# The start of a fused scan kernel: group 0 in one softplus phase and one exp phase, z ahead of the C projections, squares and setup work moved between engines and groups

## What was changed

Group 0 is made in one softplus phase and one exp phase of eight units. In the softplus phase of group 1 ScalarE also makes two squares. VectorE makes six squares of group 0 and four of group 1 (four and six before), GpSimd as many as before. TensorE makes z for ten units ahead of the C projections. The selector tile of 32 x 128 columns is gone: the weights of the bias matmul are now one column of a small tile, read by a broadcast. The ternary weight, the diagonal of Dp and the bias rows, which VectorE made during group 0, are made during groups 1 to 3. The load of Wx stands behind two loads of x, and there are fewer warm-up matmuls.

```diff
-        sel = sb("sel", [P, H, P], BF16)
+        eye = sb("eye", [P, H], BF16)
...
         def on_dve(G):
-            return (1, 2, 3, 5) if G == 0 else (0, 1, 2, 3, 4, 5) if G == 1 else ()
+            return (1, 2, 3, 5, 6, 7) if G == 0 else (0, 1, 2, 3) if G == 1 else ()
...
             load_p(1)
-            sp.dma_start(wx[:, :, :], ...).then_inc(w_in[1], 16)
             for T in (2, 3):
                 sp.dma_start(xe[:, T % 2, :, :], x_rows[:, TT * T:TT * T + TT, :]).then_inc(x_in[T % 2 + 2], 16)
+            sp.dma_start(wx[:, :, :], ...).then_inc(w_in[1], 16)
...
             act.wait_ge(w_in[0], 16)
-            selectors(0)
-            selectors(1).then_inc(setup_a, 1)
+            nc.scalar.activation(eye[:, :], cst[:, C_EYE:C_EYE + H], ACT.Copy).then_inc(setup_a, 1)
...
-            for U in range(0, HG, 4):
-                if U > 0:
-                    nc.scalar.preload_act_table_set("softplus")
-                for j in range(4):
-                    softplus(U + j)
-                nc.scalar.preload_act_table_set("exp_and_others")
-                for j in range(4):
-                    if U + j in (5, 6):
-                        square(U + j + 1)
-                    decay(U + j)
-                if U == 0:
+            for j in range(HG):
+                softplus(j)
+            nc.scalar.preload_act_table_set("exp_and_others")
+            for j in range(HG):
+                decay(j)
+                if j == 3:
                     p_xnt(STEPS, xt_first[STEPS])
                     p_xnt(STEPS + 1, xt_first[STEPS + 1])
...
                 if G == 0:
                     for j in range(HG):
                         softplus(U + j)
+                        if j == 5:
+                            square(U + 4)
+                    square(U + 5)
...
             def setup(G, j):
-                if (G, j) == (0, 0):                      # wstat from ms
+                if (G, j) == (1, 0):
...
-                if (G, j) == (0, 3):                      # ternary weight
+                if (G, j) == (2, 3):
...
-                if (G, j) == (0, 4):
+                if (G, j) == (2, 5):
...
-                if (G, j) == (0, 7):                      # dp_diag, rows_copy, rows_rest
+                if (G, j) == (3, 3):
...
+                if (G, j) == (3, 5):                      # second rows_copy, rows_rest
                     rows_copy()
                     rows_rest(1, rows_bf)
-                if (G, j) == (2, 0):                      # wfn
+                if (G, j) == (3, 7):
...
             pair_low(0)
+            p_norm(4)
             pair_hi(1)
-            p_norm(4)
+            p_norm(5)
             pair_mid(1)
-            p_norm(5)
+            ternary_sum()
             pair_low(1)
-            ternary_sum()
-            for U in (1, 2, 3):
-                square(U)
+            for j in on_dve(0):
+                square(j)
+                if j == 3:
+                    dve.wait_ge(setup_pe, 2)
+                    own(nc.vector.tensor_scalar(wstat[:, 1:2], ms[:, 0:1], 1.0 / (DM * DM), None, ALU.mult))
+                    marks["wstat"] = vs[0]
...
-                    if G == 0 and j == 3:
-                        square(5)
...
-                    if G == 0 and j == 6:
+                    if G == 0 and j == 7:
                         p_low(4, proj_first[4])
                         p_low(5, proj_first[5])
...
             def z_bias(U, c):
-                return nc.tensor.matmul(z_ps[:, U % 2, 512 * c:512 * c + 512], sel[0:K3, U % H, :],
+                return nc.tensor.matmul(z_ps[:, U % 2, 512 * c:512 * c + 512], eye[0:K3, U % H, None].to_broadcast([K3, P]),
...
-            for U in range(4):
+            for U in range(HG):
                 unit_z(U)
...
-            unit_z(4)
-            unit_z(5)
+            unit_z(8)
+            unit_z(9)
+            pe.wait_ge(setup_v, marks["wstat"])
+            for T in (0, 1):
+                project_c(T, c_bank[0][:, STEP * T:STEP * T + STEP])
             pe.wait_ge(xnt_done, STEPS + 2)
-            pe.wait_ge(setup_v, marks["wstat"])
-            for T in range(STEPS):
-                ins = project_c(T, c_bank[T // 2][:, STEP * (T % 2):STEP * (T % 2) + STEP])
+            for T in (2, 3):
+                ins = project_c(T, c_bank[1][:, STEP * (T % 2):STEP * (T % 2) + STEP])
             ins.then_inc(c_first, 1)
-            unit_z(6)
-            unit_z(7)
             for T in (STEPS, STEPS + 1):
                 project_c(T, proj_first[T][:, STEP:2 * STEP])
                 p_db(T, proj_first[T]).then_inc(proj_ready, 1)
-            unit_z(8)
-            unit_z(9)
             take(4, 0, proj_first[4])
             take(5, 0, proj_first[5])
+            for U in range(HG + 2, HG + 6):
+                unit_z(U)
             take(4, 1, proj_first[4])
             take(5, 1, proj_first[5])
-            for U in range(HG + 2, 2 * HG):
-                unit_z(U)
+            unit_z(HG + 6)
+            unit_z(HG + 7)
```

More of the change, by code:

```diff
@@ L227, in _ @@
             load_p(1)
-            sp.dma_start(wx[:, :, :], Wx.rearrange("(c k) n -> k c n", k=P)).then_inc(w_in[1], 16)
             for T in (2, 3):
                 sp.dma_start(xe[:, T % 2, :, :], x_rows[:, TT * T:TT * T + TT, :]).then_inc(x_in[T % 2 + 2], 16)
+            sp.dma_start(wx[:, :, :], Wx.rearrange("(c k) n -> k c n", k=P)).then_inc(w_in[1], 16)
             sp.dma_start(yy[:, :].rearrange("p (c i) -> p c i", c=2), Wf.rearrange("(c o) i -> o c i", o=P)
@@ L329, in _, with softplus, square @@
         def _(act):
-            def softplus(U, n=1):
-                act.wait_ge(z_ready, U + n)
+            def softplus(U):
+                act.wait_ge(z_ready, U + 1)
                 if U >= SLOTS:
[L333 to L337, removed]
+                    act.wait_ge(h_ready, U - SLOTS + 1)
+                nc.scalar.activation(da[:, U % SLOTS, :], z_ps[:, U % 2, :], ACT.Softplus).then_inc(d_ready, 1)
+            def square(U):
                 G, j = U // HG, U % HG
-                act.wait_ge(d_ready, U + n)
+                act.wait_ge(d_ready, U + 1)
                 if G >= 2:
@@ L342, in square @@
                     act.wait_ge(carry_done, carries(G - 2))
-                nc.scalar.activation(hs[:, G % 2, j:j + n, :], da[:, U % SLOTS:U % SLOTS + n, :], ACT.Square
-                                     ).then_inc(b_act, n)
+                nc.scalar.activation(hs[:, G % 2, j, :], da[:, U % SLOTS, :], ACT.Square).then_inc(b_act, 1)
             def decay(U):
@@ L392, in l_tanh_gate @@
                 nc.scalar.activation(gate_l[i], g_ps, ACT.Tanh, scale=0.5).then_inc(l_gate_done, 1)
[L394 to L397, removed]
             nc.scalar.preload_act_table_set("softplus")
@@ L647, in setup @@
             def setup(G, j):
-                if (G, j) == (0, 0):
-                    dve.wait_ge(setup_pe, 2)
-                    own(nc.vector.tensor_scalar(wstat[:, 1:2], ms[:, 0:1], 1.0 / (DM * DM), None, ALU.mult))
-                    marks["wstat"] = vs[0]
+                if (G, j) == (1, 0):
                     own(nc.vector.tensor_scalar(wstat[:, 2:3], wstat[:, 1:2], W_EPS, None, ALU.add))
@@ L704, in _ @@
             p_norm(1)
[L705 to L708, removed]
             dve.wait_ge(w_in[1], 16)
@@ L714, in _ @@
             p_norm(2)
+            dve.wait_ge(w_in[0], 16)
+            for r in range(2):
+                ins = nc.vector.tensor_scalar(less[:, r, :], ident[0:K3, 0:K3], cst[0:K3, C_KEEP + r:C_KEEP + r + 1], None,
+                                              ALU.mult)
+            own(ins)
+            marks["less"] = vs[0]
             p_norm(3)
@@ L787, in _ @@
                 if G == 0:
-                    for U in range(HG, 2 * HG):
-                        if U % HG in on_dve(1):
-                            square(U)
+                    for j in on_dve(1):
+                        square(HG + j)
             TL = GROUPS - STEPS
@@ L934, in pair_take, with warm @@
                                  start=False, stop=True, skip_group_check=True).then_inc(less_ready, 2)
-            def warm(n):
+            def warm(n, fresh):
                 for q in range(n):
-                    nc.tensor.matmul(z_ps[:, 1, P * (q % 8):P * (q % 8) + P], ones[:, :], ones[:, :], start=(q % 4 == 0),
-                                     stop=(q % 4 == 3), skip_group_check=True)
+                    nc.tensor.matmul(z_ps[:, 1, P * (q % 8):P * (q % 8) + P], ones[:, :], ones[:, :],
+                                     start=fresh and q % 4 == 0, stop=True, skip_group_check=True)
             pe.wait_ge(setup_v, marks["ones"])
-            warm(12)
+            warm(12, True)
             pe.wait_ge(w_in[0], 16)
@@ L951, in _ @@
             xt0(0)
-            warm(4)
+            warm(2, False)
             xt0(1)
-            warm(4)
             xt0(2)
@@ L958, in _ @@
             pair_db(0, cd)
+            xt0(3)
```

(32 more changed lines are left out.)

## The computation

```python
xn = layernorm(x)                                   # x: (2, 2048, 256)
ssm = xn @ Wx                                       # B (128), C (128), delta bias (32)
gate = sigmoid(xn @ Wg + bg)
delta = softplus(delta_bias[..., :, None] + B_ssm[..., None, :])      # 32 heads x 128 states
h[t] = exp(delta[t] * A) * h[t-1] + delta[t] * delta[t]
y = einsum('blhn,bln->blh', h, C_ssm)
yh = y[..., None] + xg * Dp[None, None, :, None]
s = (yh.reshape(b, l, dm) * gate) @ Wo
scale = mean(abs(weight))
w_t = clip(round(weight / (scale + 1e-10)), -1, 1)
g = silu(xn @ (w_t * scale).T + bias)
out = x + s * g
```

## The kernel as it stood

| what | value |
|---|---|
| time, median of 3 runs | 484.89 us (483.83 to 488.01) |
| time of the profiled execution | 485.32 us |
| its span | 483.5 us |
| TensorE matmul busy | 370.0 us, 77% |
| VectorE busy | 422.4 us, 87% |
| ScalarE busy | 416.1 us, 86% |
| GpSimd busy | 135.1 us, 28% |
| mean granted TensorE clock | 0.886 |

### Its profile

How to read it: one execution, slowest core, us unless ns; L and a number is a source line. 1 busy time by engine, 2 the same in 40 slices (tenths; PEclk the granted TensorE clock), 3 DMA queues, 4 the chain that set the end, 5 groups by cost and what they waited for, 6 DMA issues and landing times.

```text
span 483.5 us, 12498 instructions
## 1 busy us (share of the span) xinstructions
PE 370.0 (77%) x5351; PEld 246.9 (51%) x5351; DVE 422.4 (87%) x429; ACT 416.1 (86%) x438; POOL 135.1 (28%) x79
## 2 busy tenths in 40 slices
PE   7847562767766777788877878777888888888996
PEld 7316150344435354555645565654656555556685
DVE  5788999999799689997999899996969797988953
ACT  5197759999997999999899999999899999999110
POOL 4313033171518230312113121813131313112313
PEclk8969575576978599998999899989959999999999
DMA  6120000000000000010010101010101000010402
GB/s 196 55 69 0 22 3 0 23 3 22 3 22 3 23 1 23 3 44 24 24 43 5 43 3 45 3 43 2 46 0 46 1 26 22 17 30 3 152 26 87
DMA packets 14450, 14.60 MB, mean 30 GB/s; under 512 B 886, under 2 KB 14396, under 8 KB 14396
## 3 DMA queue, kind: packets, MB, share of 16 engines
q1 hardware_dynamic: 14096, 13.67, 9.0%
q10 hardware_dynamic: 300, 0.15, 0.1%
HBM read 9.62 MB, written 4.19 MB: 29 GB/s over the span
## 4 chain that ended last, share of the span: by engine, by line
ACT 33%; PE 26%; issue 21%; DVE 15%; POOL 2%; DMA 1%; ACTq 1%; SPq 0%; DVEq 0%; POOLq 0%
ACT da L334 12%; ACT da L355 10%; DVE hs L629 7%; ACT hs L343 5%; PE yg L836 5%; PE z_ps L813 3%; PE yg L873 3%; PE yg L881 3%; PE z_ps L809 2%; ACT L434 2%; POOL hs L276 2%; ACT L454 2%; PE ms L915 1%; DMA xe<-L_attn_x 1%; DVE dsp L530 1%
## 5 line engine op out<-in xcount | busy, mean ns | idle before, releaser
L629 DVE TENSOR_TENSOR_SCAN hs<-da,carry,hs 128x1024 f32<-128x1024 f32 x64 | 150.5, 2376 | 1.1 <-ACT da L355 1.1
L629 DVE TENSOR_TENSOR_SCAN hs<-da,hs 128x1024 f32<-128x1024 f32 x64 | 149.4, 2356 | 0.2
L355 ACT ACTIVATE da<-da,a_t 128x1024 f32<-128x1024 f32 x128 | 137.5, 1140 | 8.1 <-DVE hs L613 5.6
L334 ACT ACTIVATE da<-z_ps 128x1024 f32<-128x1024 f32 x128 | 128.7, 1032 | 12.6 <-PE z_ps L813 12.3
L276 POOL TENSOR_TENSOR hs<-da 128x1024 f32<-128x1024 f32 x32 | 75.7, 2372 | 209.9 <-DVE hs L629 140.4
L813 PE MATMUL z_ps<-dsp,sel 96*128 96x512 bf16 x256 | 85.7, 440 | 53.1 <-ACT da L334 49.3
L343 ACT ACTIVATE hs<-da 128x1024 f32<-128x1024 f32 x86 | 90.4, 1070 | 0.0
L836 PE MATMUL yg<-hs,c_seg 128*32 128x64 f32 x3968 | 66.6, 228 | 25.6 <-issue 18.2
L836 PEld LDWEIGHTS yg<-hs,c_seg 128*32 128x32 f32 x3968 | 62.0, 115 | 35.2 <-issue 35.1
L813 PEld LDWEIGHTS z_ps<-dsp,sel 96*128 96x128 bf16 x256 | 20.5, 105 | 98.8 <-ACT da L334 83.0
L881 PE MATMUL yg<-xnt,wgn 128*128 128x256 f32 x128 | 36.4, 405 | 3.5 <-ACT sg L383 3.4
(11 more groups left out here) (159 smaller groups left out, 466.5 us busy)
## 6 DMA issues: line engine op xcount, KB each, us to landing
xp<-L_attn_x SPq DMA_DIRECT2D x14, 256.0 KB, 2.7
xe<-L_attn_x SPq DMA_DIRECT2D x14, 256.0 KB, 2.7
out<-xe SPq DMA_DIRECT2D x12, 256.0 KB, 2.2
hs<-L_attn_x SPq DMA_DIRECT2D x1, 1024.0 KB, 6.0
out<-hs SPq DMA_DIRECT2D x4, 256.0 KB, 2.1
wx<-L_attn_Wx SPq DMA_DIRECT2D x1, 288.0 KB, 5.4
yy<-L_ffn_weight SPq DMA_DIRECT2D x1, 256.0 KB, 6.0
wgn<-L_attn_Wg SPq DMA_DIRECT2D x1, 256.0 KB, 3.2
```

Of the source, the lines that this page charges most:

```text
L334: nc.scalar.activation(da[:, U % SLOTS:U % SLOTS + n, :], z_ps[:, U % 2:U % 2 + n, :], ACT.Softplus).then_inc(d_ready, n)
L355: nc.scalar.activation(da[:, U % SLOTS, :], da[:, U % SLOTS, :], ACT.Exp, scale=a_t[:, h:h + 1]).then_inc(a_ready, 1)
L629: nc.vector.tensor_tensor_scan(hs[:, G % 2, j, :], da[:, U % SLOTS, :], hs[:, G % 2, j, :], start, ALU.mult, ALU.add).then_inc(h_ready, 1)
```

## Forecast, written ahead of the run

ScalarE was taken as the limit from about 69 us, so its start on group 1's exponentials counts: 7.6 us earlier, less 0.6 us for late GpSimd squares, gives minus 7.0 us, 477.9 us, range 473.5 to 482.5.

## On the chip

New time over old: 0.9947, so faster.

The changed kernel takes 484.01 us (median of 20 runs, 480.73 to 486.45); the kernel before, run beside it 20 times, takes 486.98 us. The ratio is 0.9947 with a 95% interval of 0.9927 to 0.9967, so the change brings about 2.6 us (0.0053 of 487). The forecast was 7.0 us. The profiled execution has a span of 483.0 us beside 483.5 before.

The account below looks back on a forecast made before the run.

Parts of the forecast that it names:

- The step that failed: Start of group 0: eight softplus at 0.97 us, a table load and an exp put the first scan near 35 us.
- the length of group 0: Eight scans, 7 us between them and a square: group 1's exponentials begin near 61.7 us, 7.6 us earlier.
- 13.3 us of waits and table loads gone: ScalarE, first 70 us: waits of 2.75, 2.39 and 5.62 us and two table loads at 1.28 us go.
- 5.7 back: ScalarE, before group 1's exponentials: new waits behind the splits unit 10 follows and VectorE's squares, 5.7 us.
- not 7.6: Group 1's exponentials begin near 61.7 us instead of 69.34, 7.6 us earlier.
- 0.6 us the other way: Group 3: an allowance of 0.6 us lost to GpSimd squares that come late.
- one square of 1.2 us: Between group 0's scans, ending near 60.5 us, and group 1's exponentials: one square of 1.2 us follows.
- The strongest way to the other side: Postponed work meets VectorE behind, GpSimd squares late in three groups, broadcast weights slow z at lower clock: about 488 us.

## Afterwards

### Why the prediction was wrong

The time fell by 2.6 us where 7.0 were forecast. The main cause is the new start of the kernel, the part up to the first softplus. Put back alone, with all the rest of the change kept, it gives 478.21 us and a ratio of 0.984 (the whole change: 484.01 us and 0.9947), about 5.2 us; put into the kernel before alone, it makes that kernel slower, ratio 1.0094, about 4.6 us. The change without the new start is worth some 7.8 us (0.016 of 487), and the start takes two thirds of it.

**The step that failed: the first softplus was left at 24.8 us.** The prediction counted eight softplus, a table load and an exp, which puts the first scan near 35 us only if the first softplus stays where it was. It put the new start at nothing, without a reason: neither VectorE's new order, nor the load of Wx, nor the warm-ups has a term in the sum. (TensorE's new order in the same stretch is in lines that the diff above leaves out.) The first softplus came at 28.15 us and the first scan at 38.40. Beside a profile of the changed kernel with only the old order of TensorE and VectorE, which had it at 24.17 us, two things were in it:

- The order, 1.65 us, read at VectorE's last cast in two runs whose clock was 1.00 from 8 us up to it, at 25.12 us in the new order and 23.47 in the old. In the new order VectorE normalizes block 4 (2.42 us, beside GpSimd's clearing of a buffer) before it casts the first part of the second half of the delta bias, which TensorE waits for (3.02 us idle), and makes the ternary sum before the last cast, which releases every z. Before, that cast was done at 24.12 us, after at 27.45.
- TensorE's clock, 2.33 us in the profiled execution: the last cast was done at 27.45 us, and at 25.12 in a run of the same start at a clock of 1.00. Four matmuls of the first delta bias projection took 3.62 us at a granted clock of 0.50 in 11 to 14 us, and 1.88 us in that run. With eight warm-up matmuls back the kernel took 481.33 us (0.9894, interval 0.9838 to 0.9949), so fewer warm-ups may be part of it, but the clock also differed between runs with two warm-ups.

**Right: the length of group 0.** The prediction put 36.9 us between the first softplus and the second group's exps (61.7 less 24.8), with 13.3 us of waits and table loads gone and 5.7 back. Measured are 37.3 us in the changed kernel and 37.7 us with the old start (61.68 less 24.01).

**Near, but in part by luck: the size of the gain without the start.** With the old start the changed kernel takes 7.8 us less than the kernel before; 7.0 were forecast. The two are not made of the same parts. From the first softplus to the table load behind the second group's exps the kernel before needed 53.45 us and the changed kernel with the old start 48.55, a gain of 4.9 us and not 7.6. Another 2.45 us come from a wait near 155 us that the prediction doesn't name: there ScalarE waited for a square of GpSimd that took 8.58 us. Both profiles with the old group 0 have this wait, and all six with the new one lack it; the prediction allowed 0.6 us the other way for such squares. That the wait goes because GpSimd's square meets the scans otherwise is read from the traces and wasn't tested.

**Missed, with no effect: a wait of 6.19 us.** GpSimd's square of unit 4 stands behind a reciprocal root that needs statistics which VectorE makes after its second scan; the prediction has no term for it. With the square moved ahead the wait is gone and the ratio is 0.998 (interval 0.9952 to 1.0008), no gain: VectorE works almost without a gap from 38.4 us on and sets the end of group 0, which is 37.4 us behind the first softplus instead of 37.3. In that run the moved square slowed VectorE's squares by 1.7 us and no longer two of its scans by 1.1, so what the wait is worth by itself is known to about a microsecond.

**Mis-sized: VectorE's squares before group 1.** The prediction had one square of 1.2 us before ScalarE runs free. GpSimd makes squares at the same time, four of VectorE's take 6.70 us and not 4.62, and ScalarE waits 1.66 us more. Holding GpSimd back removes that wait and brings one of 2.69 us; ratio 0.9964, no gain.

**The strongest way to the other side didn't happen.** The postponed ternary weight, diagonal and bias rows cost no visible time: the changed kernel's lead in ScalarE's table loads is 1.90 us near 78 us, 1.05 near 129, 3.61 near 156 and 1.55 at the last load, and with the old start, postponed work included, it grows from 5.70 to 8.32 us. GpSimd's squares did not come late either: behind 60 us ScalarE has no wait of note for them in either profile. The broadcast weights load as fast as the selector tile did, 103 ns each and 105 before.

**What stays open.** That the start costs 4.6 to 5.2 us is shown; how it does so is known in part only. With the new start the first softplus is 4.1 us later in one profile pair (28.15 us against 24.01 in the changed kernel with the old start) and 2.4 us in the other; 3.3 us is the difference to the kernel before. The rest appears later, in ScalarE's waits for z (from 60 us on 6.2 us in the changed kernel, 4.0 with the old start). How the 5.2 us divide between the order, the warm-ups and the place of the load of Wx isn't settled either. With the order alone put back the kernel took 482.96 us (0.9916, interval 0.9873 to 0.9959), 1.5 us of gain by the ratio; the warm-ups alone gave 2.6 us; the load alone wasn't run. With order, warm-ups and load back the kernel took 478.21 us, although its profile runs beside that of the order alone up to 72 us.

A rival of the late first softplus is therefore the clock of the whole run. Its mean over the fast runs was 0.887 in the kernel before, 0.891 and 0.889 in the two other kernels with eight warm-ups, and 0.877 to 0.885 in the five with two. Waits for z from 60 us on were 4.0, 4.0 and 4.6 us in profiles of the first three, 5.9 to 7.2 in those of the other five. Within the runs of one kernel, those at a lower clock tend to take longer: a straight line gives 2.0 us for 0.01 of clock in 22 runs of the kernel before, and 1.1 us in 20 of the changed kernel. By these slopes the 0.008 between the changed kernel and the same with the old start would be 0.8 to 1.6 us, an estimate. No run isolates this, and why the warm-ups should matter so late isn't shown.

### What to carry to other kernels

When a diff reworks a stage and also touches what stands before it, price the lead-in line by line. In this kernel, which one engine limits from there almost to the end, the late first operation was never made up: in two pairs of profiles that differ in the start, it came 4.1 and 2.4 us later, and ScalarE's last table load 6.8 and 3.8 us later. And check where a gain arises before it is credited: 7.8 us stood beside a forecast of 7.0, and a third of them came from a wait that nobody had counted. Put first on each engine what the next engine waits for; a cast of 0.7 us that stood behind 2.4 us of normalization held TensorE for 3 us. Before a long wait is credited with a cost, see whether another engine is without a gap over the same stretch: with the longest new wait here removed, the kernel was no faster. And when two runs are said to have the same clock, compare it up to the very operation that is read.

### What the runs showed of the hardware

- VectorE's squares and scans and GpSimd's squares slow each other: four VectorE squares took 4.62 us alone and 6.70 us beside GpSimd's, and two scans took 7.34 us beside them instead of 4.47. A GpSimd square took 1.89 us alone, and 8.58 us in one place, beside scans without a gap. The Trainium skill, "SBUF — State Buffer", section "Who interferes with whom", says that a VectorE instruction with two SBUF inputs contends with a GpSimd instruction that reads SBUF. The trace agrees: squares and scans read two such inputs each.
- TensorE's clock early in a kernel isn't fixed by the program: with the same instructions up to 17 us, the granted clock in 11 to 14 us was 0.50 in one execution (four matmuls in 3.62 us) and 1.00 in another (1.88 us). The Trainium skill, "TensorE: Matmul & The Clock Gate", section "What's actually happening", says that the number of matmuls at the lower clock at a kernel's start varies between runs of one kernel. The traces here show such a variation at another place: both executions stood at 1.00 up to 8 us, and then one fell at 8 to 11 us and the other only at 23 to 26 us.
- A matmul's weights read from one column by a broadcast load in 103 ns, as fast as those of a full tile of 96x128 (105 ns; means of 256 loads each).
